# Group norm and depthwise convolution: totals of squares and of sums taken at two channels of a quad instead of one, and ScalarE's passes in another order

## What was changed

Each quad now has two events on TensorE. At channel 0 the total of squares of quad t + 1 is taken over the lower rows, and at channel 1 over the upper rows; at channel 3 and channel 4 the same is done for the sums of quad t + 2. The upper half stands behind the first wide matmul of its channel, no longer at the end of the event's channel. One total of eight columns becomes two of four, so there are eight small matmul instructions more per quad, as the trace counts them. The mean's total now also waits for the root's operations (they read the same bank). ScalarE's round becomes: normalize, mean, four passes of squares, three of sums, the root of the quad whose squares were just made, the fourth pass of sums.

```diff
--- before.py
+++ after.py
@@ -36,7 +36,8 @@
 
 QUADRANTS = (0, 2, 1, 3)
 
-EVENT = 1
+ROOT_EVENT = 0
+MEAN_EVENT = 3
 
 AHEAD = 3
 
@@ -240,6 +241,8 @@
                 one, two = ((j, c - d) if c >= d else (j - 1, c - d + CG) for d in (1, 2))
                 if lead:
                     to_wide(j, c, lower, 0, 1, start=True)
+                if between is not None:
+                    between(c, upper)
                 if late:
                     pe.wait_ge(lower_wide, n)
                     pe.nop(nofuse=True)
@@ -253,7 +256,7 @@
                 if late:
                     to_wide(*one, upper, -1, 0, stop=True).then_inc(wide_made, 1)
                 if between is not None:
-                    between(lower)
+                    between(c, lower)
                 if lead:
                     if c % 2 == 0 and not (isinstance(n, int) and n < 4):
 
@@ -272,8 +275,6 @@
                     to_crossed(j, c, lower, 0, 0, start=True).then_inc(lower_crossed, 1)
                 if later:
                     to_crossed(*two, upper, 0, 1, stop=True).then_inc(crossed_made, 1)
-                if between is not None:
-                    between(upper)
 
             def total(rows, what, n):
 
@@ -288,15 +289,21 @@
             def quads(t, j):
                 first = isinstance(t, int) and t == 0
                 last = isinstance(t, int) and t == T - 1
-                what = slice(0, 1) if isinstance(t, int) and t == T - 2 else slice(0, 2)
-
-                def statistics(rows):
-                    if rows == lower:
-                        pe.wait_ge(square_made, (t + 2) * QB)
-                        if what.stop == 2:
+                def statistics(c, rows):
+
+                    at = c if rows == lower else c - 1
+                    if at == ROOT_EVENT:
+                        if rows == lower:
+                            pe.wait_ge(square_made, (t + 2) * QB)
+                            pe.nop(nofuse=True)
+                        total(rows, slice(0, 1), 2 * t + 4)
+                    if at == MEAN_EVENT and not (isinstance(t, int) and t == T - 2):
+                        if rows == lower:
+
+                            pe.wait_ge(root_made, (t + 2) * 3)
                             pe.wait_ge(sum_made, (t + 3) * QB)
                             pe.nop(nofuse=True)
-                    total(rows, what, t + 4)
+                        total(rows, slice(1, 2), 2 * t + 5)
 
                 for c in range(CG):
                     pairs = t * PAIRS + c // 2
@@ -311,7 +318,7 @@
                         if not (first and c // 2 < 2):
                             pe.wait_ge(wide_kept, pairs - 1)
                     pe.nop(nofuse=True)
-                    channel(t * CG + c, j, c, statistics if c == EVENT and not last else None)
+                    channel(t * CG + c, j, c, statistics if not last else None)
 
 
             pe.wait_ge(consts_in, 16 * (QR + 1))
@@ -345,7 +352,7 @@
             def sum_x(t, j, b):
                 act.wait_ge(loaded[j % SLOTS][b], ((t - j) // SLOTS + j // SLOTS + 1) * 16 * QR)
                 if not isinstance(t, int) or t > 0:
-                    act.wait_ge(totals_made, t + 1)
+                    act.wait_ge(totals_made, 2 * t - 1)
                 if b > 0:
                     act.wait_ge(sum_made, t * QB + b)
                 elif not isinstance(t, int) or t > 0:
@@ -354,7 +361,7 @@
                                      accum_out=sums[:, 1, b:b + 1]).then_inc(sum_made, 1)
 
             def make_mean(t, j):
-                act.wait_ge(totals_made, t + 1 if isinstance(t, int) and t == 0 else t + 2)
+                act.wait_ge(totals_made, 2 * t + 1)
                 nc.scalar.activation(minus_mean[:, j % SLOTS, :], totals[:, 1, :], ACT.Identity, scale=-1.0 / N_ALL)\
                     .then_inc(mean_made, 1)
 
@@ -369,7 +376,7 @@
                                      accum_out=sums[:, 0, b:b + 1]).then_inc(square_made, 1)
 
             def take_root(t, j):
-                act.wait_ge(totals_made, t + 2 if isinstance(t, int) and t == 0 else t + 3)
+                act.wait_ge(totals_made, 2 * t + 2)
                 if not isinstance(t, int) or t >= 1:
                     act.wait_ge(shift_made, t)
                 nc.scalar.activation(var, totals[:, 0, :], ACT.Identity, bias=eps[:, :], scale=1.0 / N_ALL)\
@@ -385,22 +392,23 @@
                 nc.scalar.activation(u_image(j % 2, b), image(j, b), ACT.Identity,
                                      scale=scale[:, b:b + 1], bias=shift[:, b:b + 1]).then_inc(u_made, 1)
 
-            def after_event(t, j):
+            def round(t, j):
+
                 left = T - 1 - t if isinstance(t, int) else T
-                if left >= 1:
-                    take_root(t + 1, j + 1)
-                if left >= 2:
-                    make_mean(t + 2, j + 2)
-                    squares(t + 2, j + 2, 0)
                 if left >= 1:
                     for b in range(QB):
                         normalize(t + 1, j + 1, b)
                 if left >= 2:
-                    for b in range(1, QB):
+                    make_mean(t + 2, j + 2)
+                    for b in range(QB):
                         squares(t + 2, j + 2, b)
                 if left >= 3:
-                    for b in range(QB):
+                    for b in range(QB - 1):
                         sum_x(t + 3, j + 3, b)
+                if left >= 2:
+                    take_root(t + 2, j + 2)
+                if left >= 3:
+                    sum_x(t + 3, j + 3, QB - 1)
 
             for q in range(QR):
                 act.dma_start(scratch[tap_rows[q]], taps[q]).then_inc(consts_in, 16)
@@ -420,7 +428,8 @@
             make_mean(1, 1)
             for b in range(QB):
                 squares(1, 1, b)
-            in_steps(act, after_event, 5, 2 * SLOTS, 3)
+            take_root(1, 1)
+            in_steps(act, round, 5, 2 * SLOTS, 3)
             act.wait_ge(added, T * CG)
             for b in range(QB // 2, QB):
                 store_half(act, b, 1)
```

## The computation

```python
def _gn(v, G=32, eps=1e-5):
    B_, C_, H_, W_ = v.shape
    g = v.reshape(B_, G, C_ // G, H_, W_)
    m = jnp.mean(g, axis=(2, 3, 4), keepdims=True)
    s = jnp.var(g, axis=(2, 3, 4), keepdims=True)
    return ((g - m) / jnp.sqrt(s + eps)).reshape(v.shape)

# kernel: 5 x 5 per channel, 8 taps at POS_IDX, the same 8 negated at NEG_IDX
conv = jax.lax.conv_general_dilated(_gn(x), kernel, window_strides=(1, 1), padding=[(2, 2), (2, 2)],
                                    feature_group_count=256)
return x + conv
```

## Baseline

| what | before |
|---|---|
| median of 3 runs | 2183.04 us (2180.07 to 2183.52) |
| profiled execution, its own time | 2172.82 us |
| its span | 2170.2 us |
| TensorE matmuls busy | 2121.3 us (98%) |
| VectorE busy | 1875.1 us (86%) |
| ScalarE busy | 1865.0 us (86%) |
| GpSimd busy | 1495.1 us (69%) |
| transfer queue, packets' time | 99.1% of 16 engines' span, 247 GB/s of HBM traffic |
| ScalarE's wait before the root, for the totals | 211.4 us in 128 roots |
| ScalarE's wait before passes over sums, for loads | 6.3 us |
| TensorE's granted clock | 0.998 |

### One profiled run, no edit

The page is one execution under the profiler, slowest core; times in us unless marked ns, Lnnn a source line. Parts: engine busy times, 40 slices in busy tenths (PEclk is TensorE's granted clock), DMA queues, the critical chain, the costliest instruction groups (busy, mean ns, idle before and its releaser), DMA issues.

```text
span 2170.2 us, 74278 instructions
## 1 busy us (share of the span) xinstructions
PE 2121.3 (98%) x25696; PEld 1556.6 (72%) x25696; DVE 1875.1 (86%) x2731; ACT 1865.0 (86%) x3058; POOL 1495.1 (69%) x1285
## 2 busy tenths in 40 slices
PE   6999999999999999999999999999999999999997
PEld 4677777777777777777777777777777777777775
DVE  6888888888888888888888888888888888888886
ACT  5888888888888888888888888888888888889882
POOL 1667777677776677776777766777767777767775
PEclk9999999999999999999999999999999999999999
DMA  9799999999999999999999999999999999999996
GB/s 198 183 252 251 254 254 253 254 255 252 255 252 260 256 251 259 254 253 252 258 255 252 259 253 254 254 254 252 254 257 254 254 251 257 255 253 253 257 239 156
DMA packets 1114708, 538.51 MB, mean 248 GB/s; under 512 B 65968, under 2 KB 1114544, under 8 KB 1114576
## 3 DMA queue, kind: packets, MB, share of 16 engines
q1 hardware_dynamic: 1111040, 535.56, 99.1%
q10 hardware_dynamic: 3536, 1.79, 0.4%
HBM read 268.65 MB, written 268.44 MB: 247 GB/s over the span
## 4 chain that ended last, share of the span: by engine, by line
PE 72%; POOL 14%; issue 10%; ACT 1%; DVE 1%; DMA 1%; POOLq 0%; ACTq 0%; DVEq 0%
PE wide L220 53%; PE crossed L227 17%; POOL xt L447 12%; PE totals L284 2%; POOL bands L441 2%; DMA xt<-x_dram 1%; ACT u L385 0%; ACT unused L367 0%; POOLq L445 0%; DVE z L506 0%; PE wide L324 0%; DVE patches L489 0%; ACT unused L353 0%; ACTq L159 0%; DVE sums L538 0%
## 5 line engine op out<-in xcount | busy, mean ns | idle before, releaser
L220 PE MATMUL wide<-patches,bands 64*64 64x480 f32 x12288 | 1938.3, 572 | 4.4 <-DVE patches L489 2.8
L447 POOL TENSOR_TENSOR xt<-xt,z 128x532 f32<-128x532 f32 x1024 | 1337.6, 1323 | 639.9 <-DVE z L506 639.2
L220 PEld LDWEIGHTS wide<-patches,bands 64*64 64x64 f32 x12288 | 989.2, 132 | 229.2 <-issue 7.7
L227 PE MATMUL crossed<-patches,bands 64*64 64x128 f32 x12288 | 1005.6, 273 | 14.4 <-DVE z L506 1.7
L227 PEld LDWEIGHTS crossed<-patches,bands 64*64 64x64 f32 x12288 | 766.5, 132 | 310.0 <-issue 260.0
L497 DVE STREAM_TRANSPOSE z<-wide 128x960 f32<-128x960 f32 x512 | 605.7, 1183 | 200.7 <-PE wide L220 187.2
L489 DVE STREAM_TRANSPOSE patches<-u 128x1216 f32<-128x1216 f32 x512 | 718.4, 1403 | 1.3 <-ACT u L385 1.2
L367 ACT ACTIVATE unused<-xt,minus_mean 128x1024 f32<-128x1024 f32 x512 | 589.1, 1151 | 22.1
L385 ACT ACTIVATE u<-xt,shift,scale 128x1024 f32<-128x1024 f32 x512 | 594.2, 1233 | 4.4 <-DVE shift L478 3.8
L353 ACT ACTIVATE unused<-xt 128x1024 f32<-128x1024 f32 x504 | 535.4, 1062 | 23.8 <-DMA xt<-x_dram 6.3
L506 DVE STREAM_TRANSPOSE z<-crossed 64x256 f32<-64x256 f32 x1024 | 458.5, 448 | 38.9 <-PE crossed L227 2.7
(11 more groups left out here) (21 smaller groups left out, 126.3 us busy)
## 6 DMA issues: line engine op xcount, KB each, us to landing
xt<-x_dram SPq DMA_DIRECT2D x2040, 128.0 KB, 3.2
out_dram<-xt SPq DMA_DIRECT2D x2032, 128.0 KB, 2.7
out_dram<-xt SPq DMA_DIRECT2D x24, 64.0 KB, 1.9
xt<-x_dram ACTq DMA_DIRECT2D x8, 128.0 KB, 9.2
out_dram<-xt ACTq DMA_DIRECT2D x8, 64.0 KB, 2.1
xt<-taps_dram ACTq DMA_DIRECT2D x4, 48.0 KB
mask<-band_mask_dram ACTq DMA_DIRECT2D x1, 15.0 KB
```

The source lines that it names most:

```text
L220: return nc.tensor.matmul(wide[halves[half], (j * CG + c) % WIDES, 0:WIDE * BLK], weights(c, rows, shift, half), moving(j, c, rows, shift) ...
L227: return nc.tensor.matmul(crossed[halves[1 - half], (j * PAIRS + c // 2) % CROSSINGS, at:at + CROSSED * BLK], weights(c, rows, shift, half ...
L447: nc.gpsimd.tensor_tensor(result, result, z[:, c % ZR, :, 0:OUTW], ALU.add).then_inc(added, 1)
```

## Forecast, written ahead of the run

It took ScalarE's loop through the totals as the bound, with TensorE/VectorE (about 0.34 us) and transfers (at most 0.42 us) limiting the gain. It took 0.27 us per quad: 127 x 0.27 = 34 us, 2183 - 34 = 2149 us, range 2124 to 2181.

## Measured

The edit hardly moved the run time (-0.16%).

| what | before | changed kernel |
|---|---|---|
| median of 18 runs each | 2179.85 us (2175.4 to 2184.51) | 2176.24 us (2172.41 to 2180.96) |
| ratio, with its 95% interval | | 0.9984 (0.9977 to 0.9991) |
| span of the profiled execution | 2170.2 us | 2175.1 us |
| ScalarE's wait before the root, for totals | 211.4 us | 7.4 us |
| ScalarE's wait before normalize, for the shift | 3.8 us | 115.5 us |

The change gained 3.6 us, 0.16%; 34 us were forecast. The profiled execution of the kernel before took 2172.82 us, less than any of its 18 runs, and that of the changed kernel 2176.92 us, in the middle of its runs; so their spans stand the other way round than the medians.

What follows compares the result with a forecast made beforehand.

Steps and rivals of the forecast that it cites:

- ScalarE waits 1.6 us in each quad for the totals: ScalarE, before its root: waits of 1.57 and 1.64 us; without them it alone could run 14.96 us per quad, not 16.56.
- The transfers have slack, at most 0.42 us per quad: Queue of loads and stores: its waits for results, (68.9 - 15.8) / 127 = 0.42 us per quad, are the most it can give.
- TensorE and VectorE would give about 0.34 us per quad: Pairs handed between TensorE and VectorE: the stall at the totals costs them about 0.34 us, VectorE's transpose wait.
- Eight more small matmuls per quad would fall mostly where TensorE waits anyway: TensorE, at the totals: eight more small matmuls per quad stand against the gain, mostly where TensorE waits anyway.
- The loss of 56 us that was named as a rival: TensorE's issue sets the pace: eight more loads cost 0.44 us per quad, 56 us, giving 2239 us; chance of slower 0.11.
- two terms: Gains per quad: about 0.34 us at TensorE and VectorE, at most 0.42 us from the transfers; 0.27 us was taken.
- The rival that was named in a sentence: Queue of loads and stores: if transfers already set the pace, nothing changes; chance of the same time 0.17.

## Looking back

### Why the prediction was only partly right

The main cause: one queue issues all 32 transfers of a quad at some 0.51 us each, about 16.5 us per quad, and that was nearly the pace of the kernel before already: from 100 to 2102 us its timeline shows at most 0.05 us between two groups of loads or stores, in either kernel. The change took ScalarE's wait for the totals away, and the kernel then stood at the queue. With two of the 32 transfers moved to ScalarE's queue, and all bytes still moved, the changed kernel takes 2154.02 us instead of 2176.24. (ScalarE's loop had 20 rounds a turn in that run instead of 10. That is not what helped: 40 rounds by themselves were worth 1.3 us, and with 10 rounds and half of the stored channels left out the kernel took 2154.56 us.)

- **ScalarE waits 1.6 us in each quad for the totals, and the change takes that wait away.** Right. The wait before the root fell from 211.4 to 7.4 us. In the kernel before this loop through the totals did set the pace, though the queue stood close to it: with half of the stored channels left out the kernel before still took 2172.54 us, while the changed kernel with the same channels left out went to 2154.56 us.
- **The transfers have slack, at most 0.42 us per quad: the step that failed.** The prediction took the queue's recorded waits for results, 68.9 us, as time that it could give. They are not slack. Some 36 us of them fell before 100 and behind 2100 us, at the two ends of the kernel, while the prediction took off only 15.8; for the rest the timeline shows no pause of more than 0.05 us between two groups of transfers. In the changed kernel, with the stores starting 9.3 us (median) behind their results, the recorded waits still read 58.5 us. The lag of the stores was the thing to read, and it stood in the trace before: the results of a quad were ready at 1007.61 us, their stores begun at 1011.58. With half of the stored channels left out this lag is 0.03 us in either kernel. The loads and stores alone, with no other work, took 2131.27 us. The changed kernel uses the queue less at its two ends: 198, 182 and 168 GB/s in the first two and the last of 40 slices, of 54.4 us each, against some 254 in between. From these figures 2131 + 46 - 6 = 2171 us is an estimate of what such a kernel can reach with one queue; 46 us is what the three slices lose, and 6 us what the transfers alone lose in their own first and last slice, at 234 and 245 GB/s. Both kernels stand within 9 us of this estimate.
- **TensorE and VectorE would give about 0.34 us per quad.** Less than half of it. The stretch between VectorE's transposes across the scale and shift got 0.28 us shorter in the quad that was read, and one other 0.19 us, but the two remaining ones grew by 0.17 and 0.15 us. With half of the stored channels left out the changed kernel's quad takes 16.39 us against 16.54 in the kernel before, so the term is 0.15 us per quad; by the times of the two kernels with these channels left out it is 18 us in all.
- **Eight more small matmuls per quad would fall mostly where TensorE waits anyway.** Right as far as tried: with half of the stored channels left out, the kernel took 2156.55 us without the second of the two totals and 2154.56 with it. The loss of 56 us that was named as a rival did not come.
- **The sum.** 34 us were forecast from two terms, both too large: 18 us is what the engines could give, and the queue let 3.6 us of them through. The range, 2124 to 2181 us, held the time by its width and not by the reasoning: the kernel before, at 2179.85 us, lies in it as well. The rival that was named in a sentence, transfers already setting the pace so that nothing changes, came close to the truth.

The Trainium skill, Perfetto Trace Analysis, section "What 'DMA-bound' means", lists, among the things on which a kernel bound by its transfers can be bound, the sequencer of the issuing engine, whose track is then solid with transfers. The trace agrees: SyncE's queue was issuing for 1981 of the 2002 us from 100 us on, in the kernel before and in the changed one (summed from the timelines).

What stays open: what holds TensorE and VectorE at 16.38 us in the median quad, and which part of the queue takes the 0.51 us per transfer. The bytes hardly set it: twelve stores in a row took a median 0.52 us each with all channels and 0.48 us with half of them.

### What to carry to other kernels

Before a wait of one engine is counted as gain, look when the transfer queue starts a store against when its result is ready, and whether it pauses at all. Here a lag of 3.9 us in every quad, and no pause, stood for a queue without slack, although no engine waited much for a load yet; with slack the lag was 0.03 us. The table of the queue's waits did not show this; the two timelines side by side did. Where one queue issues everything, moving a few transfers to another is a cheap way to learn, and to lift, its limit.

### What the runs showed of the hardware

With loads and stores alone, one queue's packets took 98.7% of the 16 engines' span at 252 GB/s, which looks like full engines. With the same transfers on two queues the packets' time was 57.5% and 57.4%, which sum to more than the span, and the rate was 340 GB/s: 1580.54 us instead of 2131.27, one run each. So the share near 100% told here that the one queue was full, and not that the engines were. With all engines of the kernel at work, two transfers of 32 on ScalarE's queue were enough to free 22 us, at 2154.02 us.

The Trainium skill, DMA: Bandwidth & Descriptors, section "Issuing engines are not separate DMA queues", says that issuing from several engines only saves the sequencer's time for issuing, which is usually small. Here the transfers are rows of 512 bytes, 128 KB each, and the saving was 26% of the time of the transfers alone, which is not small; the measurement decides.
